# Input and output in blocks of 2 KB runs in place of 8 KB rows, in a block-attention kernel

### Which function is being tuned?

```python
y = einsum('oc,bchw->bohw', w_ptg, x) + b_ptg          # 48 channels, padded to 512 x 512
y = pixel_unshuffle(y, 8); yb = blocks_of_4x4_tokens(y) # 16 tokens x (3 * 1024)
qn, qt, g = yb[:, :, :1024], yb[:, :, 1024:2048], yb[:, :, 2048:]
sa = softmax(einsum('bik,bjk->bij', qn, qt), axis=2)
o = pixel_shuffles_back(einsum('bij,bjc->bic', sa, g))[:, :, :504, :504]
return einsum('oc,bchw->bohw', w_out, o) + b_out + x
```

### Which lines change?

In memory, a half unit of x or out is now four blocks (RUNS = 4). Block c holds quarter c of each partition's row, for the 128 partitions in turn: runs of 512 elements (496, or 384 in the last unit), at a pitch of an odd multiple of 64 elements: 576 for 512 and for 496, 448 for 384. The gap behind each run is not transferred. A transfer still moves one half unit, between the same tile of SBUF and memory, now as 128 x 4 runs. The number of transfers, the waits and all compute instructions are as they were. The host lays x out and reads out back by the new layout.

```diff
+RUNS = 4
         def dram_part(t, u, h):
-            first = 128 * (HALVES * sum(part_size(v) for v in range(u)) + h * part_size(u))
-            return t[first:first + 128 * part_size(u)].rearrange("(p f) -> p f", p=128)
+            sizes = [128 * RUNS * row_pitch(part_size(v) // RUNS) for v in range(u + 1)]
+            first = HALVES * sum(sizes[:u]) + h * sizes[u]
+            laid = t[first:first + sizes[u]].rearrange("(c p f) -> p c f", c=RUNS, p=128)
+            return laid[:, :, 0:part_size(u) // RUNS]
+        def slot_runs(u, h):
+            return slot_part(u, h).rearrange("p (c f) -> p c f", c=RUNS)
             def load(u, h):
-                sp.dma_start(slot_part(u, h), dram_part(x, u, h)).then_inc(x_loaded[u % SLOTS][h], 16)
+                sp.dma_start(slot_runs(u, h), dram_part(x, u, h)).then_inc(x_loaded[u % SLOTS][h], 16)
             def store(u, h):
                 act.wait_ge(out_kept, kept_before(u, h + 1))
-                act.dma_start(dram_part(out, u, h), slot_part(u, h)).then_inc(out_stored[u % SLOTS][h], 16)
+                act.dma_start(dram_part(out, u, h), slot_runs(u, h)).then_inc(out_stored[u % SLOTS][h], 16)
+def row_pitch(size):
+    return 64 * (-(-size // 64) | 1)
```

More of the change, by code:

```diff
@@ L481, in lay_out_params, with to_runs, from_runs, unit_size @@
     return par
+def row_pitch(size):
+    return 64 * (-(-size // 64) | 1)
+def to_runs(pixels):
+    runs = pixels.reshape(HALVES, 128, RUNS, -1).swapaxes(1, 2)
+    laid = np.zeros(runs.shape[:3] + (row_pitch(runs.shape[3]),), runs.dtype)
+    laid[..., :runs.shape[3]] = runs
+    return laid.reshape(-1)
+def from_runs(laid, shape):
+    size = int(np.prod(shape)) // (HALVES * RUNS * 128)
+    return laid.reshape(HALVES, RUNS, 128, -1)[..., :size].swapaxes(1, 2).reshape(shape)
+def unit_size(ch, columns, sides):
+    return HALVES * RUNS * 128 * row_pitch(ch * PATCH * PATCH * columns * sides // (HALVES * RUNS * 128))
 def units_of(part, height, width):
@@ L531 @@
     shapes = [(columns, sides) for row, sides, column, columns in units[0]]
-    size = sum(ch * PATCH * PATCH * columns * sides for columns, sides in shapes)
+    size = sum(unit_size(ch, columns, sides) for columns, sides in shapes)
     nc = build_program(size, shapes, w_out.shape[1], inside.shape[1])
@@ L536 @@
         image, part = divmod(core, parts)
-        pixels = [pixels_of(padded[image], unit).reshape(-1) for unit in units[part]]
+        pixels = [to_runs(pixels_of(padded[image], unit)) for unit in units[part]]
         in_maps.append({"x": np.concatenate(pixels), "params": at_end if part else inside})
@@ L546 @@
             shape = (HALVES, ch, HALVES, PATCH // HALVES, PATCH // HALVES, columns, sides)
-            count = ch * PATCH * PATCH * columns * sides
-            made = results[core]["out"][first:first + count].reshape(shape)
+            count = unit_size(ch, columns, sides)
+            made = from_runs(results[core]["out"][first:first + count], shape)
             out[image, :, row:row + sides * PATCH, column * PATCH:(column + columns) * PATCH] = (
```

### What does the profiler show before the change?

How to read it: one execution, slowest core, us unless ns; L and a number is a source line. 1 busy time by engine, 2 the same in 40 slices (tenths; PEclk the granted TensorE clock), 3 DMA queues, 4 the chain that set the end, 5 groups by cost and what they waited for, 6 DMA issues and landing times.

```text
span 203.7 us, 5325 instructions; the slowest of 8 cores (200.5 to 203.7 us)
## 1 busy us (share of the span) xinstructions
PE 176.3 (87%) x2087; PEld 57.2 (28%) x2087; DVE 137.7 (68%) x240; ACT 77.8 (38%) x158; POOL 2.5 (1%) x12
## 2 busy tenths in 40 slices
PE   6397979999999999999999999999999799877400
PEld 1023132323323242323232324242323224232100
DVE  0003137978888888888687888797979487975930
ACT  2055645264445353444435343545454244410000
POOL 1000000000000000000000000000000200000000
PEclk9999999999999999999999999999999999999855
DMA  5999999999999999999999999999999999999993
GB/s 153 235 314 335 333 335 338 307 314 327 344 314 326 322 331 357 317 332 335 328 332 320 327 318 331 330 327 341 317 315 297 352 401 365 344 348 354 380 365 137
DMA packets 9527, 65.69 MB, mean 322 GB/s; under 512 B 1184, under 2 KB 1312, under 8 KB 5408
## 3 DMA queue, kind: packets, MB, share of 16 engines
q1 hardware_dynamic: 4896, 32.79, 56.2%
q10 hardware_dynamic: 4608, 32.57, 40.3%
HBM read 32.79 MB, written 32.57 MB: 321 GB/s over the span
## 4 chain that ended last, share of the span: by engine, by line
PE 67%; DVE 17%; issue 5%; DMA 3%; ACT 2%; DVEq 0%; ACTq 0%; SPq 0%
PE PS L355 38%; DVE X L311 12%; PE PS L409 12%; PE PS L388 9%; PE PS L369 6%; DVE OF L299 4%; DMA par<-params 3%; PE PS L375 2%; ACT QKG L215 2%; DVE GT L294 1%; ACT QKG L217 0%; DVEq L48 0%; SPq L164 0%; ACTq L237 0%; DVE S L267 0%
## 5 line engine op out<-in xcount | busy, mean ns | idle before, releaser
L355 PE MATMUL PS<-X,par 128*32 128x512 f32 (+2 forms) x768 | 96.4, 602 | 3.7 <-DMA par<-params 3.5
L311 DVE SCALAR_TENSOR_TENSOR X<-PS,par,X 128x512 f32<-128x512 f32 (+2 forms) x128 | 84.4, 724 | 0.0
L220 ACT ACTIVATE QKG<-PS,par 128x496 f32<-128x496 f32 (+1 forms) x84 | 57.3, 683 | 65.3 <-PE PS L355 65.3
L409 PE MATMUL PS<-OF,par 32*128 32x512 f32 (+2 forms) x256 | 36.3, 631 | 4.7 <-DVE X L311 3.7
L294 DVE STREAM_TRANSPOSE GT<-QKG 128x1024 f32<-128x1024 f32 x16 | 19.9, 1246 | 30.0 <-ACT QKG L217 17.3
L355 PEld LDWEIGHTS PS<-X,par 128*32 128x32 f32 x768 | 19.4, 111 | 57.6 <-issue 55.8
L369 PE MATMUL PS<-QKG 128*64 128x64 f32 x512 | 19.5, 226 | 5.7 <-issue 4.1
L299 DVE STREAM_TRANSPOSE OF<-PS 128x1024 f32<-128x1024 f32 x16 | 20.0, 1249 | 5.7 <-PE PS L388 5.7
L369 PEld LDWEIGHTS PS<-QKG 128*64 128x64 f32 x512 | 16.8, 137 | 19.3 <-issue 19.3
L388 PE MATMUL PS<-GT,PT 32*32 32x256 f32 x512 | 21.4, 386 | 0.1
L232 ACT ACTIVATE E<-S,negmax 128x64 f32<-128x64 f32 x16 | 5.6, 350 | 24.3 <-DVE negmax L272 24.3
(11 more groups left out here) (14 smaller groups left out, 15.3 us busy)
## 6 DMA issues: line engine op xcount, KB each, us to landing
X<-x SPq DMA_DIRECT2D x16, 1024.0 KB, 24.6
out<-X ACTq DMA_DIRECT2D x16, 1024.0 KB, 24.1
X<-x SPq DMA_DIRECT2D x14, 992.0 KB, 24.1
out<-X ACTq DMA_DIRECT2D x14, 992.0 KB, 25.9
X<-x SPq DMA_DIRECT2D x2, 768.0 KB, 23.6
out<-X ACTq DMA_DIRECT2D x2, 768.0 KB, 8.3
par<-params SPq DMA_DIRECT2D x1, 160.0 KB, 10.8
par<-params SPq DMA_DIRECT2D x1, 51.5 KB, 7.1
```

Of the source, the lines that this page charges most:

```text
L220: nc.scalar.activation(kept, made, ACT.Identity, bias=bias[:, kind:kind + 1]).then_inc(qkg_kept, 1)
L311: nc.vector.scalar_tensor_tensor(out=place, in0=made, scalar=bias[:, OUT_BIAS:OUT_BIAS + 1], in1=place, op0=ALU.add, op1=ALU.add).then_inc ...
L355: mm = nc.tensor.matmul(PS[quarter(r), proj_bank(u, j), 0:row_size(u)], W[:, kind, :], slot_rows(u, h, r, 1), start=True, stop=True)
L409: mm = nc.tensor.matmul(PS[:, out_bank(u, h) + q, 0:ROWS * PARTCOLS * size], WO[quarter(q), :], mixes, start=True, stop=True)
```

### How fast was the old version?

| what | value |
| --- | --- |
| time, median of 2 runs | 205.19 us (204.9 to 205.48) |
| profiled execution: time; span of its slowest core | 205.25 us; 203.7 us |
| spans of the eight cores | 200.5 to 203.7 us |
| busy: TensorE, VectorE, ScalarE | 176.3, 137.7, 77.8 us |
| DMA packets; bytes; mean rate | 9,527; 65.69 MB; 322 GB/s |
| median from issue to landing: 1 MB load; 1 MB store | 24.6 us; 24.1 us |

### What was expected?

It took TensorE (98% busy mid-span) and the DMA engines (always with packets under way, 322 GB/s) as almost level bounds. 205.2 us plus 3.8 for packets minus 1.5 at the end gave 207.5 us, range 200 to 220.

### What happened to the run time?

The kernel now needs 6.9% more time.

The changed kernel takes 219.32 us (median of 11 runs, 217.57 to 223.26) against 204.89 us on the same chip: ratio 1.069, 95% interval 1.065 to 1.073. It is slower. Medians are over all executions; ratios and their intervals compare only those in the chip's usual, faster state. The spans of the eight cores are 212.1 to 218.8 us, against 200.5 to 203.7 us.

What follows compares the result with a forecast made beforehand.

Steps and rivals of the forecast that it cites:

- The diff leaves all work on TensorE, VectorE and ScalarE alone.: Whole kernel: compute engines' work stays unchanged, only what the DMA engines do changes; no term in the sum.
- hardly any slack in the transfers: Late loads: the last land at about 172.1 us, while TensorE begins the last unit's second half at 171.55 us.
- A fixed cost of a packet: DMA engines: 1,536 more packets each at an assumed 5 ns, 7.7 us; half put down, 3.8 us slower.
- the end gains 1 to 2 us by smaller packets: After TensorE's last matmul: smaller packets and better spread shorten the last store's 8.3 us landing; 1.5 us subtracted.
- a better spread of addresses pays part back: DMA transfers: the new pitch, 2,304 bytes instead of 8,192, offsets part of the 7.7 us packet cost; no separate size.
- The strongest way to not slower: Whole kernel: wider spread lifts reads, fixed cost hides, TensorE keeps 98%, start and tail change; 203 us, no own chance.

### Why the prediction had the side right and the size wrong

The prediction was 207.5 us, 1.1% slower, range 200 to 220 us, with even chances of "within 2%" and "slower by over 2%". Measured were 219.32 us against 204.89 us, a ratio of 1.069 (1.065 to 1.073). The time lies just inside the range, but the loss is six times the forecast.

The main cause: the change makes four times as many packets (33 in place of 9 for each DMA engine and transfer), the queue of the stores no longer takes a store at once, and the store is issued by ScalarE, which stands until it does. On the slowest core eleven store issues took 1.1 to 6.3 us in place of 0.34 us; ScalarE, held, did not empty PSUM, TensorE waited 11.3 us for its copies and ran at the lower clock after such waits (busy 186.4 us in place of 176.3). With the changed layout kept, the stores moved to SyncE and twelve half units loaded ahead in place of sixteen, the holds of ScalarE and most of the slow clock went and the ratio fell from 1.069 to 1.039. That issue order costs 0.9% by itself, with the layout of before; taken off, 1.030 is left. So of the loss of 6.9% the holds of ScalarE are 3 to 4 points and 2 KB packets with ScalarE free of them about 3.0.

- "The diff leaves all work on TensorE, VectorE and ScalarE alone." This is the step that failed. The arithmetic is untouched, but ScalarE also issues the stores, and an issue takes longer when many packets are pending. The term for it in the sum was nothing. The kernel before had a sign: of the sixteen loads that SyncE issues at the start, four of the last five took 2.5 to 7.5 us, with 68 to 77 packets pending on each DMA engine before the new ones, and the maximum of 7,544 ns stood in the prediction's own rows. Its stores, in 8 KB packets, found at most 44 pending and took 0.34 us (all but the first, whose 3.6 us came with nothing pending). An estimate from these: 44 packets of stores with 9 each are about 160 with 33 each, well above the count at which issues wait.
- That there is hardly any slack in the transfers, as the last loads land just as TensorE needs them. Right for the kernel before, but in the changed kernel the wait for x was never the binding wait: TensorE waited 0 to 1.1 us for x, because the holds slowed TensorE first, and late in the kernel the DMA engines were only 0.76 busy (170 to 190 us). With the stores on SyncE TensorE waited 4.1 to 9.0 us for x, but 0.7 to 7.4 us in that issue order with 8 KB rows too, so only part of this wait is the packets'.
- A fixed cost of a packet, 7.7 us of engine time for each engine at an assumed 5 ns, half of it hidden: 3.8 us. With the stores on SyncE in both layouts the ratios are 1.039 and 1.009, so 2 KB packets cost 3.0%, about 6 us, with no hold of ScalarE. That agrees in kind with the assumed term and is 1.6 times its size. The rate from 30 to 160 us fell from 332 to 321 GB/s by the change, and from 325 to 317 GB/s with the stores on SyncE (means of the cores). At these rates the 65.69 MB of a core take 5 to 7 us longer, an estimate, or 3 to 4 ns for each of the 1,536 packets that an engine has more. So the 5 ns, a guess with no row behind it, came near by luck, and halving it was the error of this term. How much of the 3.0% is SyncE's own longer issues is open, and the two parts of the loss need not add up, as each limit hides the other.
- That the end gains 1 to 2 us by smaller packets. From TensorE's last matmul to the end it did take 8.0 us in place of 9.8 (means of the cores), and the last stores land in 4.3 us in place of 8.3, but the size came by luck: the computation is late and the queue nearly empty, a consequence of the loss. Where it is not, with the stores on SyncE, this end took 13.2 us with 2 KB packets and 10.2 us with 8 KB.
- That a better spread of addresses pays part back. With four blocks and no gaps behind the runs the ratio was 1.066 by one run, against 1.069 with gaps, so no gain from the gaps is shown. Old and new order of the blocks with like packets were not compared.
- The strongest way to not slower, 203 us with TensorE at 98%, needed ScalarE to empty PSUM in time. It did until 60 us and not after.

Still open is what exactly an issue waits for. It is not bytes: the stores' queue of before took 9 more packets of 8 KB at once with 44 pending on each DMA engine, some 380 KB in all, and that of the change held ScalarE with 65 pending and 33 new ones of 2 KB, some 190 KB. It is not the other issuer: with 2 KB runs for the loads alone, ScalarE issued in 0.34 us four times inside one load issue of 20.45 us. The Trainium skill, in the section "DMA Instruction — HWDGE (DVE, Sync)" of Perfetto Trace Analysis, has the descriptor generator locked for exclusive use by one sequencer; a wait for that lock did not show here, and the measurement decides. It is not one fixed mean count either. Before the new packets are counted, 69 to 79 were pending at the held issues with 17 packets a store, 54 to 100 with 33, where others passed at once with up to 92, and with 2 KB runs for the stores alone the count was as low as 28. The fullest single DMA engine may decide; the records used here don't tell the engines apart.

### What carries over to other kernels?

Count packets as well as bytes: before a transfer is cut into shorter runs, read the longest issue in the view of the DMA's line, see how many packets are pending in steady state, and ask which engine issues it. An engine that also computes should not issue transfers whose queue can fill, since it hands its hold to whoever waits for it. Moving the issues to an idle engine does not make the packets free: here 1.039 was left of 1.069. And keep the packets of loads and stores alike in size where both queues are full: cutting only the stores or only the loads was worse (1.097 and 1.109) than cutting both (1.069).

### What did the runs show of the hardware?

- A DMA issue on ScalarE or SyncE took 0.33 to 0.34 us for 9 packets per DMA engine and 0.37 to 0.38 us for 33 with few pending; with many pending up to 8.4 us on ScalarE (2 KB stores alone) and 21.9 us on SyncE (2 KB loads alone). ScalarE's first store issue took 2.6 to 5.3 us with none pending.
- The two queues shared the DMA engines unequally when packet sizes differed. From 44 to 60 us, with 2 KB loads and 8 KB stores, they moved 107 and 223 GB/s, and 1 MB landed in 33.2 and 10.4 us; with 8 KB loads and 2 KB stores 239 and 89 GB/s, and 11.4 and 25.1 us; with 8 KB both ways 169 and 168 GB/s, and 24.6 and 24.1 us.
- With eight cores running, 2 KB packets brought 321 GB/s per core where 8 KB packets brought 332, a loss of 3%; with loads and stores issued by SyncE alone it was 317 and 325.
- After a wait of 3.93 us that ended at 90 us, TensorE's granted clock was 0.56 from 90 to 100 us, and eight projections took 1.88 us in place of 1.04 us.
